# Cross-attention and low-rank feed-forward: reordering the groups on TensorE, and an undivided first v

### What is the reference?

```python
def attention(query, key, value, position_ids, src_mask, Wq, Wk, Wv, Wo):   # H=32 heads, KVH=8, D=128
    q, k, v = query @ Wq, key @ Wk, value @ Wv          # E=512 -> 4096, 1024, 1024, split into heads
    q = q * cos + rotate_half(q) * sin                  # k likewise; cos, sin gathered by position
    k, v = repeat(k, 4), repeat(v, 4)                   # 4 query heads share one k and v head
    scores = where(mask == 0, -1e9, einsum('bhqd,bhkd->bhqk', q, k) / sqrt(D))
    return einsum('bhqk,bhkd->bhqd', softmax(scores), v).reshape(b, s, H * D) @ Wo
...
x = x + attention(layernorm(x), ctx, ctx, pos, mask, Wq, Wk, Wv, Wo)
x = x + (silu(gate) * up) @ U2 @ V2 + b2                # gate, up from layernorm(x) @ U1 @ V1 + b1
```

### What does the change do?

- The scores of group g are followed by the values (`attend`) of group g-1, then by a projection or an output unit, and then by the transposes of group g's own probabilities. The second k is projected before the first output unit; the lists of ScalarE and VectorE follow.
- The first v is multiplied undivided in float32, chunk by chunk; the second v is still divided.
- The first k goes into the bank `YB`, which the output sums use later; the q units and the second k then share `QB` anew.
- The rows of x are transposed after the third of the first k's four chunks. The context is divided after that, not first.
- A fifth unit (the fourth q) comes by chunks. GpSimd rotates the first k and q before it makes the mask.
- The inverse deviation takes two VectorE steps less.

```diff
-UNITS = [("k", 0), ("q", 0), ("v", 0), ("q", 1), ("q", 2), ("q", 3), ("o", 0), ("k", 1), ("q", 4), ("v", 1), ("q", 5),
-         ("o", 1), ("q", 6), ("o", 2), ("q", 7), *(("o", _g) for _g in range(3, NG))]
+UNITS = [("k", 0), ("q", 0), ("v", 0), ("q", 1), ("q", 2), ("q", 3), ("k", 1), ("o", 0), ("q", 4), ("o", 1), ("q", 5),
+         ("q", 6), ("v", 1), ("q", 7), ("o", 2), *(("o", _g) for _g in range(3, NG))]
-BY_CHUNKS = 4
+BY_CHUNKS = 5
-SPLIT_UNITS = [u for u in UNITS if u[0] in "vo"]
+SPLIT_UNITS = [u for u in UNITS if u[0] == "o" or u == ("v", 1)]
+X_AFTER = 3
-TURNS = [u for u in UNITS if u in ROPES or u == ("v", 1)]
+TURNS = [u for u in UNITS[1:] if u in ROPES or u == ("v", 1)]
...
         def turn(u):
+            if u == ("k", 0):
+                return YB[:]
             return OB[:, 0] if u == ("v", 0) else QB[TURNS.index(u) % 2][:]
... ScalarE
-                nc.scalar.activation(std[:], ve[:], ACT.Sqrt).then_inc(std_ok, 1)
+                nc.scalar.activation(std[:], mv[:, 1:2], ACT.Sqrt, bias=eps[:]).then_inc(std_ok, 1)
...
-            act.wait_ge(c_in, 16)
-            copy(ch[:], cf[:]).then_inc(ch_ok, 1)
             deviation(0)
             table(ACT.Exp)
             rows_by_features()
-            high(2)
+            context_high()
             tables_by_place()
             values(0)
             exp(0)
-            high(1)
             probs_by_keys(0)
             high(1)
             exp(1)
             heads_high(0)
+            high(1)
             probs_by_keys(1)
+            high(1)
             exp(2)
... VectorE
             def inverse_deviation(n):
                 dve.wait_ge(std_ok, n + 1)
                 step(nc.vector.reciprocal(root[:], std[:]))
-                step(nc.vector.scalar_tensor_tensor(refine[:], ve[:], root[:], root[:], ALU.mult, ALU.mult))
-                step(nc.vector.tensor_scalar(refine[:], refine[:], -0.5, 1.5, ALU.mult, ALU.add))
-                tt(scale[:], root[:], refine[:], ALU.mult).then_inc(scale_ok, 1)
+                step(nc.vector.scalar_tensor_tensor(refine[:], root[:], minus_half[:], root[:], ALU.mult, ALU.mult))
+                nc.vector.scalar_tensor_tensor(scale[:], refine[:], 1.5, root[:], ALU.add, ALU.mult).then_inc(scale_ok, 1)
... TensorE
+            def first_values():
+                u = ("v", 0)
+                for c in range(CHUNKS):
+                    pe.wait_ge(*arrived(u, c))
+                    ins = nc.tensor.matmul(turn(u), cf[:, c, :], raw[:, slot(u), c, :], start=c == 0,
+                                           stop=c == CHUNKS - 1)
+                ins.then_inc(projected_ok, 1)
...
-            project(("k", 0))
+            project(("k", 0), range(X_AFTER))
             pe.wait_ge(ident_ok, 1)
             pe.wait_ge(xn_ok, 1)
             for c in range(EC):
                 ins = nc.tensor.transpose(TQ[:, c * P:(c + 1) * P], xn[:, c * P:(c + 1) * P], ident[:])
             ins.then_inc(xT_full, 1)
+            project(("k", 0), range(X_AFTER, CHUNKS))
             project(("q", 0))
...
-            scores(0)
+            step(0)                      # scores(g), then attend(g - 1)
             project(("q", 2))
-            scores(1)
             transpose_probs(0)
-            project(("q", 3), (0, 1))
-            attend(0)
-            project(("q", 3), (2, 3))
-            output(0, (0, 1))
-            output(0, (2, 3))
-            scores(2)
-            transpose_probs(1)
+            project(("q", 3))
+            step(1)
             project(("k", 1))
-            attend(1)
+            transpose_probs(1)
+            output(0, (0, 1))
+            step(2)
             project(("q", 4))
+            transpose_probs(2)
+            output(0, (2, 3))
+            output(1, (0, 1))
...
```

More of the change, by code:

```diff
@@ L43 @@
 CHUNKS = 4
-BY_CHUNKS = 4
-SLICED = {"q": 2, "k": 1, "v": 1, "o": 0}
-SPLIT_UNITS = [u for u in UNITS if u[0] in "vo"]
+BY_CHUNKS = 5
+SLICED = {"q": 3, "k": 1, "v": 1, "o": 0}
+SPLIT_UNITS = [u for u in UNITS if u[0] == "o" or u == ("v", 1)]
 NTH_SPLIT = {u: n for n, u in enumerate(SPLIT_UNITS)}
@@ L118, in xattn_ffn @@
         stats, mv = sb("stats", [P, 2, 6]), sb("mv", [P, 2])
-        ve, std, root, refine, scale = (sb(n, [P, 1]) for n in ("ve", "std", "root", "refine", "scale"))
+        eps, minus_half, std, root, refine, scale = (
+            sb(n, [P, 1]) for n in ("eps", "minus_half", "std", "root", "refine", "scale"))
         ones = sb("ones", [P, P])
@@ L141, in xattn_ffn @@
         ln_step, ve_ok, std_ok, scale_ok, xn_ok = (sem(n) for n in ("ln_step", "ve_ok", "std_ok", "scale_ok", "xn_ok"))
-        ones_ok, dev_full = sem("ones_ok"), sem("dev_full")
+        ones_ok, eps_ok, dev_full = sem("ones_ok"), sem("eps_ok"), sem("dev_full")
         usum_step, usum_ok, ucol_full, ucol_ok, u1_ok = (
@@ L237, in _ @@
                 bounds_check=MAX_POS - 1).then_inc(rope_in, 16)
-            pool.wait_ge(mask_in, 16)
-            nc.gpsimd.tensor_scalar(mask8[:], mask_raw[:].unsqueeze(1).to_broadcast([P, 2, B * S]), 0.0, 0.0,
-                                    ALU.is_equal, ALU.is_equal).then_inc(mask_ok, 1)
             def rotate(u):
@@ L251, in rotate @@
                 nc.gpsimd.tensor_tensor(o, a, b[:, :, ::-1, :], ALU.add).then_inc(rot_ok, 1)
-            for u in ROPES:
+            rotate(("k", 0))
+            rotate(("q", 0))
+            pool.wait_ge(mask_in, 16)
+            nc.gpsimd.tensor_scalar(mask8[:], mask_raw[:].unsqueeze(1).to_broadcast([P, 2, B * S]), 0.0, 0.0,
+                                    ALU.is_equal, ALU.is_equal).then_inc(mask_ok, 1)
+            for u in ROPES[2:]:
                 rotate(u)
@@ L311, in rows_by_features, with context_high @@
                 copy(xT[:], TQ.rearrange("p (h q) -> p h q", h=GH)).then_inc(xT_ok, 1)
+            def context_high():
+                act.wait_ge(c_in, 16)
+                copy(ch[:], cf[:]).then_inc(ch_ok, 1)
             def values(i):
@@ L340, in _ @@
             table(ACT.Sqrt)
-            act.wait_ge(c_in, 16)
-            copy(ch[:], cf[:]).then_inc(ch_ok, 1)
+            act.wait_ge(eps_ok, 1)
             deviation(0)
@@ L354, in _ @@
             heads_high(0)
+            high(1)
             probs_by_keys(1)
+            high(1)
             exp(2)
-            high(2)
             heads_high(1)
-            high(2)
+            high(1)
             probs_by_keys(2)
+            heads_high(2)
             exp(3)
-            values(1)
-            heads_high(2)
             high(2)
             probs_by_keys(3)
+            heads_high(3)
             exp(4)
-            heads_high(3)
-            high(3)
+            high(2)
             probs_by_keys(4)
+            high(2)
+            values(1)
+            high(1)
+            heads_high(4)
             exp(5)
             high(1)
-            heads_high(4)
-            high(1)
             probs_by_keys(5)
+            high(2)
             exp(6)
             heads_high(5)
-            high(4)
             probs_by_keys(6)
+            high(2)
+            heads_high(6)
             exp(7)
-            heads_high(6)
-            high(1)
+            high(2)
             probs_by_keys(7)
@@ L412, in _ @@
             nc.vector.memset(ones[:], 1.0).then_inc(ones_ok, 1)
+            nc.vector.memset(eps[:], EPS).then_inc(eps_ok, 1)
             dve.wait_ge(pos_in, 16)
@@ L428, in step @@
                 dve.wait_ge(ln_step, steps[0])
+            half_ok = [0]
             def variance(parts):
-                step(nc.vector.bn_aggr(mv[:], stats[:, 0:parts]))
-                nc.vector.tensor_scalar(ve[:], mv[:, 1:2], EPS, None, ALU.add).then_inc(ve_ok, 1)
+                nc.vector.bn_aggr(mv[:], stats[:, 0:parts]).then_inc(ve_ok, 1)
+                dve.wait_ge(ve_ok, half_ok[0] + 1)
+                half_ok[0] += 1
+                step(nc.vector.tensor_scalar(minus_half[:], mv[:, 1:2], EPS, -0.5, ALU.add, ALU.mult))
             def inverse_deviation(n):
@@ L464, in rope_products, with context_low @@
                    ALU.mult).then_inc(rope_mul, 1)
+            def context_low():
+                dve.wait_ge(ch_ok, 1)
+                tt(cl[:], cf[:], ch[:].bitcast(F32), ALU.subtract).then_inc(cl_ok, 1)
             def masked(g):
@@ L488, in heads_low @@
                 tt(ls, heads_out, hs.bitcast(F32), ALU.subtract).then_inc(o_low, 1)
-            dve.wait_ge(ch_ok, 1)
-            tt(cl[:], cf[:], ch[:].bitcast(F32), ALU.subtract).then_inc(cl_ok, 1)
             dve.wait_ge(x_in, 16)
@@ L497, in _ @@
             nc.vector.tensor_scalar(xn[:], x[:], mv[:, 0:1], scale[:], ALU.subtract, ALU.mult).then_inc(xn_ok, 1)
-            low(2)
+            context_low()
             rope_products(("k", 0))
@@ L504, in _ @@
             rope_products(("q", 2))
+            rope_products(("q", 3))
             masked(1)
-            low(2)
+            low(1)
+            normalise(1)
             heads_low(0)
-            normalise(1)
```

(104 more changed lines are left out.)

### What does the profiler show before the change?

How to read it: one execution, slowest core, us unless ns; L and a number is a source line. 1 busy time by engine, 2 the same in 40 slices (tenths; PEclk the granted TensorE clock), 3 DMA queues, 4 the chain that set the end, 5 groups by cost and what they waited for, 6 DMA issues and landing times.

```text
span 110.3 us, 2060 instructions; the slowest of 8 cores (108.7 to 110.3 us)
## 1 busy us (share of the span) xinstructions
PE 102.6 (93%) x793; PEld 89.8 (81%) x793; DVE 65.1 (59%) x118; ACT 54.0 (49%) x134; POOL 22.7 (21%) x23
## 2 busy tenths in 40 slices
PE   6988799899998899999999999999999999899980
PEld 6968695699987689998899979977777878799960
DVE  0047008906567723979969686895798735627521
ACT  5026228202258019476735917706977934376520
POOL 3030003844040120044004052047000050040000
PEclk9999999999999999999999999999999999999999
DMA  3699999999999999999999999999810000000002
GB/s 25 157 357 326 290 327 326 355 342 312 327 351 321 354 333 354 333 318 318 333 324 330 342 324 322 340 334 302 175 34 0 0 0 0 6 0 0 0 0 95
DMA packets 6632, 25.05 MB, mean 227 GB/s; under 512 B 1104, under 2 KB 1584, under 8 KB 4448
## 3 DMA queue, kind: packets, MB, share of 16 engines
q1 hardware_dynamic: 6416, 24.74, 69.5%
q0 software_dynamic: 64, 0.20, 0.6%
q10 hardware_dynamic: 144, 0.00, 0.1%
HBM read 24.67 MB, written 0.26 MB: 226 GB/s over the span
## 4 chain that ended last, share of the span: by engine, by line
PE 63%; DMA 16%; SPq 11%; ACT 4%; issue 2%; DVE 1%; DVEq 0%
PE QB L594 17%; DMA raw<-wo_d 16%; SPq L204 8%; PE YB L617 7%; PE YB L621 6%; PE YB L618 6%; PE SB L644 6%; PE OB L671 4%; PE OB L786 2%; PE TP L654 2%; PE QB L793 2%; ACT wh L273 2%; PE QB L617 2%; PE QB L621 2%; PE QB L618 2%
## 5 line engine op out<-in xcount | busy, mean ns | idle before, releaser
L594 PE MATMUL QB<-xT,raw 128*128 128x128 f32 x256 | 31.2, 278 | 1.0 <-ACT xT L273 0.7
L594 PEld LDWEIGHTS QB<-xT,raw 128*128 128x128 f32 x256 | 29.4, 192 | 2.4 <-ACT xT L273 0.9
L410 DVE TENSOR_TENSOR wl<-raw,wh 128x1024 fp32r<-128x1024 f32 x20 | 25.2, 1271 | 8.4 <-ACT wh L273 8.3
L273 ACT ACTIVATE wh<-raw 128x1024 fp32r<-128x1024 f32 x20 | 20.6, 1053 | 14.8 <-PE YB L621 6.8
L251 POOL TENSOR_TENSOR qT<-t 128x512 f32<-128x512 f32 x8 | 12.0, 1503 | 31.3 <-DVE t L410 31.3
L323 ACT ACTIVATE probs<-sm,rmax 128x64 f32<-128x64 f32 x32 | 10.8, 339 | 7.4 <-DVE rmax L475 7.4
L617 PE MATMUL YB<-wh,oh 128*128 128x512 f32 x28 | 11.9, 425 | 0.8 <-ACT oh L273 0.8
L618 PE MATMUL YB<-wh,ol 128*128 128x512 f32 x28 | 11.1, 395 | 0.0
L410 DVE TENSOR_TENSOR t<-QB,cos 128x512 f32<-128x512 f32 x10 | 6.9, 689 | 5.7 <-PE QB L594 5.7
L644 PEld LDWEIGHTS SB<-kT,qT 64*128 64x128 f32 x128 | 7.8, 187 | 1.9 <-issue 1.5
L644 PE MATMUL SB<-kT,qT 64*128 64x64 f32 x128 | 8.9, 278 | 0.0
(11 more groups left out here) (108 smaller groups left out, 132.5 us busy)
## 6 DMA issues: line engine op xcount, KB each, us to landing
raw<-wo_d SPq DMA_DIRECT2D x8, 1024.0 KB, 16.2
raw<-wq_d SPq DMA_DIRECT2D x6, 1024.0 KB, 20.8
raw<-wq_chunks_d SPq DMA_DIRECT2D x8, 256.0 KB, 9.0
v<-v_d SPq DMA_DIRECT2D x1, 1376.0 KB, 18.2
raw<-wk_chunks_d SPq DMA_DIRECT2D x4, 256.0 KB, 6.6
raw<-wv_chunks_d SPq DMA_DIRECT2D x4, 256.0 KB, 9.1
raw<-wk_d SPq DMA_DIRECT2D x1, 1024.0 KB, 20.3
raw<-wv_d SPq DMA_DIRECT2D x1, 1024.0 KB, 24.2
```

The source lines that it names most:

```text
L273: return nc.scalar.activation(dst, src, ACT.Copy)
L410: return nc.vector.tensor_tensor(o, a, b, op)
L594: return nc.tensor.matmul(dst[:, n // 2, n % 2], raw[:, slot(u), c, n * P:(n + 1) * P], src[:, c, :], start=start, stop=c == CHUNKS - 1, s ...
```

### How long did it take before?

| | before |
|---|---|
| time, median of 3 runs | 111.77 us (111.69 to 112.21) |
| the profiled execution's own time | 112.12 us |
| its span, slowest core (all: 108.7 to 110.3) | 110.3 us |
| TensorE busy | 102.6 us (93%) |
| VectorE busy | 65.1 us (59%) |
| ScalarE busy | 54.0 us (49%) |
| GpSimd busy | 22.7 us (21%) |
| weights read from HBM | 24.67 MB |

### What happened to the run time?

Change in run time: -2.9%.

| | before | after |
|---|---|---|
| time, median of 4 runs | 111.98 us | 108.66 us (108.40 to 108.97) |
| ratio after to before | | 0.9706 (95% interval 0.9668 to 0.9744) |
| the profiled execution's own time | 112.12 us | 108.64 us |
| its span, slowest core (all cores) | 110.3 us (108.7 to 110.3) | 106.8 us (105.2 to 106.8) |
| TensorE busy | 102.6 us | 100.3 us |

The account below looks back on a forecast made before the run. TensorE was taken to set the time. Gains of 0.69 + 0.34 + 0.6 + 0.2 against costs of 0.3 + 0.3 gave about 1.2 us, plus perhaps 0.4 us for jitter: 110.2 us, range 109.2 to 111.5 us.

Parts of the forecast that it names:

- the deferral of the values behind the next scores: In the groups, attend placed after the next scores: removes a smaller wait, some 0.2 us gained.
- The undivided first v: At the start, the first v multiplied undivided on TensorE: 3.5 to 3.8 us, a cost of 0.3 us more.
- The wait for the first k's bank: Before the second q, which no longer waits for the first k's bank: 0.34 us gained.
- The last chunk of the first k behind the transposes: At the start, this chunk covers the first q's wait for the transposed rows (xT): 0.69 us gained.
- The wait of 0.83 us before the first output unit: In group 0, the second k projection and the transposes fill most of this wait: 0.6 us gained.
- What came in its place: First output unit lands later, about 34.6 us; ScalarE splits it before group 1's exponentials: 0.3 us of new waiting.
- The tail: At the end, the shorter second normalisation brings nothing: scale is ready before the 1.06 us of filler matmuls ends.
- The way to a slower kernel: ScalarE, behind the late output unit, delays groups 1 and 2 by over 1 us each: 112.6 us; slower, chance 0.09.
- absorbed jitter: In the later stages, the chunk order and earlier k let them absorb jitter: perhaps 0.4 us gained.

### Why was the prediction wrong in size?

The measured 108.66 us lie below the range of 109.2 to 111.5 us; the direction was right. (The kernel takes its weights in units of 1 MB: "the second q" is the projection with the second unit of the query weights, "an output unit" one of the output projection; "values" are the probabilities times v of one group.)

- **Main cause, left out of the sum.** The prediction gave the deferral of the values behind the next scores 0.2 us, for a closed wait. That wait was real, but stood on two of the eight cores only (0.3 us, counted from start to start). The deferral is worth about 2 us, the largest part of the measured gain, for a reason that the prediction doesn't have. TensorE loses time at every passage between multiplications over 64 rows (scores, values) and over 128 rows (all others): the last distance before it grows from 105 or 112 ns to 201 to 205 ns, and the first behind it from 105 to 112 ns to 154 to 214 ns. With the values directly behind the scores in seven groups, 14 passages go, 294 ns a group, 2.06 us; in the traces of all eight cores the stretch from the second q to the last output product shrank by 1.98 us. With one projection multiplication put back between scores and values in each of the seven groups, and nothing else, the kernel took 111.22 us instead of 108.66 us, so this alone brings back most of the 3.3 us. The prediction looked for printed idle times, and a passage prints none: the overlapping durations hide it.
- **The undivided first v, wrong sign.** It was charged 0.3 us, at 3.5 to 3.8 us of TensorE against 3.3 us divided; measured, start to start, it takes 3.44 us where nothing waits. It isn't the count of a q unit, as the prediction says, but a quarter of it (8 instructions for 32), each over 512 columns in place of 128. The 3.3 us begin with the first product of the divided v. They leave out that TensorE stood idle before it, until two chunks had landed and ScalarE had divided them (0.7 us from the last rotary transpose to the v on the eight cores' mean, 0.11 us after the change). On that mean the second q started 4.70 us after the last rotary transpose before, and 3.85 us after the change. The wait for the first k's bank (0.34 us on the slowest core), counted apart in the prediction, is part of this 0.85 us; it went as forecast. With the first v divided again alone the kernel took 109.66 us, 1.0 us (0.3 to 1.7) more. Part of that is a lower clock on the cores that had waited longest: the one execution in which no core's mean clock was under 0.998 took 109.24 us.
- **The last chunk of the first k behind the transposes, right where it acts, hardly worth anything at the end.** The first q starts 0.70 us earlier on the mean of the cores, as forecast with 0.69, though the slowest core then waits for its chunks. But put back alone, the transposes behind all four chunks gave 108.77 us: the first q started 0.95 us, the second q 0.57 us and the last product only 0.34 us later. Where TensorE comes earlier, it waits for chunks of weights (0.93 and 1.10 us on the slowest core) or, in group 1, for the exponentials.
- **The wait of 0.83 us before the first output unit.** It stood on two cores, the slowest among them, with 0.1 to 0.2 us on two others, and went; it was forecast with 0.6 us. What came in its place was forecast with 0.3 us: the first output unit landed at 34.7 us (34.6 forecast), and four of the eight cores waited behind it in group 1. On the mean of the cores these balance: the distance from the scores of group 1 to those of group 2 is 0.42 us above the least core's before and 0.45 us after. On the slowest core of both traces they don't: from the second q to the last output product it gains 3.29 us, of which some 1.05 us are this wait and 0.3 us the one before group 0's values.
- **The tail, right.** The shorter second normalisation gave nothing, since the filler multiplications behind it end later; from the last sum of y to the end both take 15.6 us.
- **The way to a slower kernel** was that ScalarE, held behind the late first output unit, would delay groups 1 and 2 by over 1 us each. It happened in part: in group 1 one early core lost 1.3 us (0.8 us before the transposes, 0.5 us before the output unit) and three others 0.5 to 0.8 us. In group 2 no core lost anything: from its scores to those of group 3 it is 8.3 us on all eight.

The forecast terms, 1.2 us plus 0.4 us for absorbed jitter, came to 1.6 us. The 0.4 us had no row behind it, and no run measures it. With 2.06 us more for the passages the sum would be 3.7 us; that this is near the measured gain is partly luck, as the term for the v had the wrong sign and the one for the first k's last chunk was hardly felt. The traces show 1.5 us at the start and 2.0 us in the groups, 3.5 us together, and the measured time fell by 3.3 us.

### What carries over to other kernels?

In a kernel whose TensorE is busy almost throughout, count the places where it passes between multiplications over part of its rows and over all of them, and put those of one kind side by side; read it from start-to-start distances, because no wait is shown. Do it only where the joined parts' inputs are ready a whole unit earlier: the adjacency alone in the old order gave 0.5 us of a possible 1.5 us, since ScalarE's copy of the probabilities stood behind other work. A slower product that needs no preparation can win against a faster one at a point where TensorE would wait for the preparation; here it won 0.6 to 1.0 us.

### What did the runs show of the hardware?

- A round trip into 64-row multiplications and back costs TensorE about 340 ns beside the work: 338 ns by distances in the kernel with one multiplication between scores and values. Within scores and values the instructions start in pairs, 7 ns apart, with 105 ns to the next pair. The kernel writes these multiplications for the lower and the upper 64 rows in turn; whether the two of a pair lie in different halves isn't shown.
- With the first v divided, cores 2 and 4 sat idle before it for 2.6 and 1.7 us, and then had half the clock for some us. Core 2 by stretches (us; busy time of TensorE, its weight loads, VectorE, ScalarE and GpSimd; granted clock, DMA share, GB/s):

```profile
15.00:18.00 3.00, 0.59 (x6) 0.35 (x4) 0.00 (x0) 1.00 (x1) 0.00 (x0) 1.00 1.01 304
18.00:20.00 2.00, 1.80 (x6) 1.25 (x7) 1.89 (x2) 1.82 (x6) 0.00 (x0) 0.94 1.01 343
20.00:22.00 2.00, 2.00 (x6) 1.54 (x5) 2.00 (x4) 0.18 (x1) 0.15 (x1) 0.50 1.02 335
22.00:24.00 2.00, 2.00 (x12) 1.81 (x12) 0.95 (x2) 0.60 (x1) 2.00 (x2) 0.71 1.08 370
```

  The granted clock of 0.50 at 20 to 22 us is the 1.2 GHz level, and came less than 2 us after the work had begun again, at 18.20 us. A product printed with 0.39 us elsewhere has 0.63 us there. Core 4 has 0.50 in the same stretch; core 5, which waited 1.5 us, kept the full clock. Cores 2 and 4 took 0.7 to 1.5 us longer than the others from the first v to the scores of group 1. So part of that run's time on its slowest core is the clock's, and a wait early in the kernel can cost more than its own length.
